# Nineteen of 22 units by seven products, the second pass's sums and the last tile's end on VectorE

### Which function is being tuned?

```python
x = x + _layernorm(_L0_attn_ref(_layernorm(x, axis=-1), w_gate, w_up, w_down), axis=-1)
x = x + _layernorm(_L0_ffn_ref(_layernorm(x, axis=-1), W_gate, W_up, W_down), axis=-1)

def _L0_attn_ref(x, w_gate, w_up, w_down):      # I = 1376, k = I / 2
    s = silu(einsum('bsh,ih->bsi', x, w_gate))
    _, idx = top_k(-abs(s), k)                  # the k smallest of each row become zero
    s = s with s[row, idx] = 0
    s = s * einsum('bsh,ih->bsi', x, w_up)
    return einsum('bsi,hi->bsh', s, w_down)

def _L0_ffn_ref(x, W_gate, W_up, W_down):
    return (silu(x @ W_gate.T) * (x @ W_up.T)) @ W_down.T
```

### What does the change do?

- The number of plain units in the first pass goes from 4 to 3, so unit 3 goes by seven products; the down product of tile 15 (at D15) follows the third unit instead of the fourth.
- VectorE forms the second pass's four sums of x, which GpSimd formed; the left operand of unit 12 is split after the seventh down tile rather than the fifth.
- For the very last tile, VectorE subtracts the mean itself, and then multiplies by the reciprocal deviation and adds the residual in one instruction for each half; before, GpSimd formed a bias, ScalarE normalised each half, and VectorE added.
- Round the last selection (tile 15), the order of the queues of SyncE, ScalarE, VectorE and GpSimd is another: the selection comes ahead of the x tiles' statistics and of most right operands on VectorE, the copy of its result (move_h) ahead of unit 1's stores, and the x tiles XE are normalised and moved one unit later.

```diff
     PSEQ = [1, 2, 3, 6, 5, 4, 7]
-    PLAIN = 4
+    PLAIN = 3
...
         guess_done, unit_done, step_done = map(sem, ("guess_done", "unit_done", "step_done"))
-        half_done = sem("half_done")
+        half_done, ycentred = map(sem, ("half_done", "ycentred"))
...
-        D15 = 4
+        D15 = 3
...
         R_AT = {2: (1,), 3: (2,), 5: (3,), 6: (6, 5), 7: (4, 7)}
-        LEFT_AT = {3: JC, 4: JC + 1}
+        SUM_AT = {5: TSEQ[:2], 6: TSEQ[2:]}
+        LEFT_AT = {3: JC, 6: JC + 1}
...
         XE = range(XT2 - S_TILES, XT2 - GT)
-        X_MOVED_AT = dict(enumerate(XE))
+        X_MOVED_AT = {u + 1: a for u, a in enumerate(XE)}
+        XU = {PLAIN + 1: XE[3]}
...
                     load_left(v)
+                    if v == PLACES.index("a"):
+                        load_down()
...
                     load_tile(1, 0)
+                if u == 1:
+                    move_h(TILES - 1)
...
                 if u == 1:
-                    move_h(TILES - 1)
...
                     load_res(TILES - 1)
-                elif u == 3:
-                    load_down()
...
                     store(TILES - 1)
+                elif u == D15 + 2:
...
                 q = b % 4
-                if b < XT2 - 1:
-                    nc.scalar.activation(y_bank(b)[:, :], y_bank(b)[:, :], ACT.Identity, bias=ybias[:, q:q + 1],
-                                         scale=yrstd[:, q:q + 1]).then_inc(ynorm_done, 1)
-                    return
-                for i in range(2):
-                    cols = slice(i * HALF, (i + 1) * HALF)
-                    nc.scalar.activation(ylast[:, cols], y_bank(b)[:, cols], ACT.Identity, bias=ybias[:, q:q + 1],
-                                         scale=yrstd[:, q:q + 1]).then_inc(ynorm_done, 1)
+                nc.scalar.activation(y_bank(b)[:, :], y_bank(b)[:, :], ACT.Identity, bias=ybias[:, q:q + 1],
+                                     scale=yrstd[:, q:q + 1]).then_inc(ynorm_done, 1)
...
                 act.wait_ge(m_done, M_AT[u, 1])
+                if u == 3:
+                    act.wait_ge(h_moved, 64 * TILES)
...
             count(last, 4)
+            left_hi(2)
+            count(last, 5)
...
             right_hi(0, 5)
-            left_hi(2)
             silu_quad(1, 0)
-            count(last, 5)
...
             right_hi(0, 4)
-            left_hi(3)
...
             split_h_hi(last)
-            left_hi(4)
-            silu_quad(3, 0)
-            silu_quad(3, 1)
+            left_hi(3)
             right_hi(0, 7)
+            normalise_y(last)
...
                 silu_gate0(u)
-                if u == 4:
-                    normalise_y(last)
...
                     tile_hi(S_TILES + r + 2, 1)
-                normalise_y(TILES + S_TILES + r)
+                if r < S_TILES - 1:
+                    normalise_y(TILES + S_TILES + r)
...
                     dve.wait_ge(xres_in[b % 2], 16 * (b // 2 + 1))
-                if b == XT2 - 1:
-                    for i in range(2):
-                        cols = slice(i * HALF, (i + 1) * HALF)
-                        dve.wait_ge(ynorm_done, b + i + 1)
-                        nc.vector.tensor_tensor(res_buf(b)[:, cols], ylast[:, cols], res_buf(b)[:, cols],
-                                                ALU.add).then_inc(half_done, 1)
-                    return
...
+
+            def last_y():
+
+                b = XT2 - 1
+                q = b % 4
+                nc.vector.tensor_scalar(ylast, y_bank(b)[:, :], ymv[:, q, 0:1], None,
+                                        ALU.subtract).then_inc(ycentred, 1)
+                dve.wait_ge(lastres_in[b % 2], 16)
+                dve.wait_ge(ycentred, 1)
+                dve.wait_ge(yr_done, b + 1)
+                for i in range(2):
+                    cols = slice(i * HALF, (i + 1) * HALF)
+                    nc.vector.scalar_tensor_tensor(res_buf(b)[:, cols], ylast[:, cols], yrstd[:, q:q + 1],
+                                                   res_buf(b)[:, cols], ALU.mult, ALU.add).then_inc(half_done, 1)
...
-            def right_sum(i):
+            def right_sum(g, i):
...
                 if i == TSEQ[0]:
-                    for a in (TILES + S_TILES - 2, TILES + S_TILES - 1):
+                    for r in (S_TILES - 2, S_TILES - 1):
+                        a = TILES + S_TILES * g + r
                         dve.wait_ge(x_moved[POS[a] % 2], 64 * (moved(a) // 2 + 1))
-                    dve.wait_ge(g_done, 3 * TILES)
+                    if g == 0:
+                        dve.wait_ge(g_done, 3 * TILES)
+                    else:
+                        dve.wait_ge(m_done, UNIT_AT[JC - 1])
                 else:
-                    dve.wait_ge(r_sum[0], TSEQ.index(i))
-                if i == 7:
+                    dve.wait_ge(r_sum[g], TSEQ.index(i))
+                if (g, i) == (0, 7):
...
                 b11, b12, b21, b22 = (x_quad(k, half).bitcast(F32) for k in range(2) for half in range(2))
-                p, q = {5: (b12, b11), 6: (b22, right_sum_at(0, 5)), 4: (right_sum_at(0, 6), b21), 7: (b22, b12)}[i]
-                nc.vector.tensor_tensor(right_sum_at(0, i), p, q, ALU.subtract).then_inc(r_sum[0], 1)
+                p, q = {5: (b12, b11), 6: (b22, right_sum_at(g, 5)), 4: (right_sum_at(g, 6), b21), 7: (b22, b12)}[i]
+                nc.vector.tensor_tensor(right_sum_at(g, i), p, q, ALU.subtract).then_inc(r_sum[g], 1)
...
                 dve.wait_ge((silu0_done, silu1_done)[half], u + 1)
-                if u in (0, 3):
-                    dve.wait_ge(h_moved, 64 * (TILES - 1 + u // 3))
+                if u == 0:
+                    dve.wait_ge(h_moved, 64 * (TILES - 1))
...
             for i in TSEQ:
-                right_sum(i)
+                right_sum(0, i)
             h_quad(0, 1)
-            x_stats(XE[0])
             find_below(last)
-            x_normalise(XE[0])
...
             y_stats(last - 1)
+            find_flag(last)
+            left_lo(2)
+            select(last)
+            swap_h(last)
+            x_stats(XE[0])
+            h_quad(1, 0)
+            x_normalise(XE[0])
+            h_quad(1, 1)
+            add_residual(last - 1)
+            right_lo(0, 6)
             x_stats(XE[1])
-            left_lo(2)
+            right_lo(0, 5)
             x_normalise(XE[1])
-            find_flag(last)
-            right_lo(0, 6)
-            select(last)
-            right_lo(0, 5)
-            swap_h(last)
-            add_residual(last - 1)
-            h_quad(1, 0)
-            h_quad(1, 1)
+            right_lo(0, 4)
+            h_quad(2, 0)
+            split_h_lo(last)
+            h_quad(2, 1)
             left_lo(3)
-            right_lo(0, 4)
+            right_lo(0, 7)
             x_stats(XE[2])
-            h_quad(2, 0)
+            y_stats(last)
             x_normalise(XE[2])
-            h_quad(2, 1)
-            split_h_lo(last)
-            left_lo(4)
-            x_stats(XE[3])
-            h_quad(3, 0)
-            x_normalise(XE[3])
-            h_quad(3, 1)
-            right_lo(0, 7)
+            add_residual(last)
...
                     left_lo(u + 1)
-                if u == D15:
-                    y_stats(last)
+                if u in XU:
+                    x_stats(XU[u])
                 sum_u4(u)
+                if u in XU:
+                    x_normalise(XU[u])
+                if u == JC - 1:
+                    tile_lo(0, 0)
                 gate1(u)
-                if u == D15:
-                    add_residual(last)
...
                     split_pair_lo(k)
-                if u == JC - 1:
-                    tile_lo(0, 0)
...
                 y_stats(TILES + r)
+                for i in SUM_AT.get(r, ()):
+                    right_sum(1, i)
...
                 y_stats(TILES + S_TILES + r)
-                add_residual(TILES + S_TILES + r)
+                if r < S_TILES - 1:
+                    add_residual(TILES + S_TILES + r)
+            last_y()
...
                 nc.gpsimd.tensor_tensor(yrstd[:, q:q + 1], yvar[:, q:q + 1], half[:, :], ALU.pow).then_inc(yr_done, 1)
+                if b == XT2 - 1:
+                    return
...
-
-            def right_sum(i):
-
-                if i == TSEQ[0]:
-                    pool.wait_ge(m_done, UNIT_AT[JC - 1])
-                    for a in (XT2 - 2, XT2 - 1):
-                        pool.wait_ge(x_moved[POS[a] % 2], 64 * (moved(a) // 2 + 1))
-                elif i != 7:
-                    pool.wait_ge(r_sum[1], TSEQ.index(i))
-                b11, b12, b21, b22 = (x_quad(k, half).bitcast(F32) for k in range(2) for half in range(2))
-                p, q = {5: (b12, b11), 6: (b22, right_sum_at(1, 5)), 4: (right_sum_at(1, 6), b21), 7: (b22, b12)}[i]
-                nc.gpsimd.tensor_tensor(right_sum_at(1, i), p, q, ALU.subtract).then_inc(r_sum[1], 1)
...
             y_rstd(last - 1)
-            for a in XE[1:3]:
-                x_rstd(a)
+            x_rstd(XE[1])
             left_sums(PLAIN)
```

(10 more changed lines are left out.)

### What did one profiled run look like?

How to read it: one execution, slowest core, us unless ns; L and a number is a source line. 1 busy time by engine, 2 the same in 40 slices (tenths; PEclk the granted TensorE clock), 3 DMA queues, 4 the chain that set the end, 5 groups by cost and what they waited for, 6 DMA issues and landing times.

```text
span 723.3 us, 9783 instructions
## 1 busy us (share of the span) xinstructions
PE 710.0 (98%) x3193; PEld 596.5 (82%) x3193; DVE 569.3 (79%) x980; ACT 380.0 (53%) x594; POOL 246.5 (34%) x372
## 2 busy tenths in 40 slices
PE   8999999999999999999999999999999999999996
PEld 7888788888888888888888888878877888877885
DVE  7789788889889888896889489987777898876342
ACT  5886577666666756667563234433344333323231
POOL 0422223332222332223241156613456665621001
PEclk9999999999999999999999999999999999999999
DMA  8641424333455344554322986345752533334441
GB/s 272 202 111 62 97 70 99 63 82 89 108 128 112 85 96 91 129 118 101 106 89 61 226 254 194 102 139 133 210 138 78 156 117 117 100 101 140 143 136 44
DMA packets 126214, 88.56 MB, mean 122 GB/s; under 512 B 66416, under 2 KB 106608, under 8 KB 126160
## 3 DMA queue, kind: packets, MB, share of 16 engines
q1 hardware_dynamic: 126160, 87.91, 45.0%
HBM read 49.87 MB, written 18.87 MB: 95 GB/s over the span
## 4 chain that ended last, share of the span: by engine, by line
PE 71%; DVE 8%; issue 7%; POOL 6%; ACT 5%; DMA 2%; SPq 0%; DVEq 0%; POOLq 0%; ACTq 0%
PE gu_ps L804 13%; PE y_ps L745 13%; PE gu_ps L731 11%; PE tr_ps L804 10%; PE tr_ps L731 8%; PE gu_ps L826 5%; PE tr_ps L826 4%; PE gu_ps L779 3%; PE tr_ps L779 3%; ACT junk L928 2%; POOL move L1769 1%; DMA stage<-in_L_attn_w_gate 1%; POOL yrstd L1753 1%; DVE below L1363 1%; POOL thr L1772 1%
## 5 line engine op out<-in xcount | busy, mean ns | idle before, releaser
L928 ACT ACTIVATE junk<-absv,thr 128x1383 bf16<-128x1383 f32 x96 | 139.1, 1449 | 42.9 <-POOL thr L1772 42.1
L745 PE MATMUL y_ps<-down_hi,hT 128*128 128x512 f32 x352 | 109.0, 391 | 0.0
L1769 POOL TENSOR_SCALAR move<-sgn 128x1 f32<-128x1 f32 x80 | 42.4, 530 | 107.6 <-ACT junk L928 107.5
L745 PEld LDWEIGHTS y_ps<-down_hi,hT 128*128 128x128 f32 x352 | 66.1, 188 | 14.4
L745 PE MATMUL y_ps<-down_lo,hT 128*128 128x512 f32 x176 | 69.3, 394 | 0.4 <-DVE hT L1273 0.4
L731 PE MATMUL gu_ps<-gate_hi,xT 128*128 128x460 f32 (+1 forms) x232 | 67.5, 372 | 0.0
L731 PE MATMUL gu_ps<-up_hi,xT 128*128 128x460 f32 (+1 forms) x232 | 67.2, 371 | 0.0
L1753 POOL TENSOR_TENSOR yrstd<-yvar,half 128x1 f32<-128x1 f32 x32 | 22.3, 696 | 91.8 <-DVE yvar L1282 91.7
L731 PEld LDWEIGHTS gu_ps<-gate_hi,xT 128*128 128x128 f32 x232 | 43.9, 189 | 4.9
L731 PEld LDWEIGHTS gu_ps<-up_hi,xT 128*128 128x128 f32 x232 | 43.6, 188 | 5.1
L1746 POOL TENSOR_TENSOR xrstd<-xvar,half 128x1 f32<-128x1 f32 x32 | 22.9, 715 | 68.6 <-DVE xvar L1245 68.5
(11 more groups left out here) (312 smaller groups left out, 1890.2 us busy)
## 6 DMA issues: line engine op xcount, KB each, us to landing
absv<-prod SPq DMA_DIRECT2D x64, 176.0 KB, 3.4
h_scratch<-prod SPq DMA_DIRECT2D x38, 256.0 KB, 2.8
xin<-x_scratch SPq DMA_DIRECT2D x18, 256.0 KB, 3.0
xres<-in_L_attn_x SPq DMA_DIRECT2D x16, 256.0 KB, 3.6
x_scratch<-xres SPq DMA_DIRECT2D x16, 256.0 KB, 2.8
xg_even<-xin SPq DMA_DIRECT2D x64, 64.0 KB, 2.5
up_lo<-h_scratch SPq DMA_DIRECT2D x8, 512.0 KB, 3.7
up_hi<-h_scratch SPq DMA_DIRECT2D x8, 512.0 KB, 4.3
```

The costliest lines, as they stand in the source:

```text
L745: last = nc.tensor.matmul(y_ps[:, :], h, w[:, c, :], start=(c == 0 and i == 0), stop=(c == JC - 1 and i == 2))
L928: nc.scalar.activation(junk[:, 0:I + PAD], absv[:, q, A0 - PAD:A0 + I], ACT.Sign, bias=thr[:, q:q + 1], scale=-1.0, accum_out=sgn[:, q:q + ...
L1769: stepped(nc.gpsimd.tensor_scalar(move[:, :], sgn[:, q:q + 1], sgn[:, q:q + 1], float((WINDOW - 1) ** 2) + 0.5, ALU.mult, ALU.is_gt))
```

### How fast was the old version?

| what | before |
|---|---|
| time, median of 3 runs (725.26 to 725.48) | 725.38 us |
| the profiled execution | 725.1 us |
| its span | 723.3 us |
| TensorE busy (PE) | 710.0 us, 98% |
| VectorE busy (DVE) | 569.3 us, 79% |
| ScalarE busy (ACT) | 380.0 us, 53% |
| GpSimd busy (POOL) | 246.5 us, 34% |
| mean granted TensorE clock | 0.998 |

### What was predicted before the run?

TensorE, busy 98% of the span, was taken to bound the kernel; 1.4 + 1.0 + 0.6 - 0.2 = 2.8 us saved, 725.4 to 722.6 us, range 721.6 to 724.8; faster by over 0.2% had 0.78.

### What happened to the run time?

Change in run time: -0.37%.

The time went from 725.32 us (725.05 to 725.48, six runs) to 722.47 us (722.03 to 723.45, six runs): the ratio is 0.9963, with an interval from 0.9953 to 0.9973, and 2.85 us less. The profiled execution of the kernel after took 722.52 us with a span of 720.7 us, against 725.1 and 723.3 us before.

A forecast was written before the change was run, and what follows sets the result against it.

The forecast's parts named there:

- The unit: Fourth unit of the first pass: eight products to seven, 48 matmuls to 42, 1.4 us less TensorE work, 0.2 us new wait allowed.
- Its condition: At the last tile's down product, needed 9 us sooner: the new orders end its split within about 1 us of the need.
- The forecast's way to slower: Loads hold the last selection's copy, split moves 3 of 9 us, TensorE waits 6 us: about 728.6 us; slower 0.08.
- The second pass's start: TensorE's 0.9 us wait for the last residual: VectorE gains four sums, loses a left split and GpSimd's competition; 0.6 us gained.
- The tail: Last tile after the final product: VectorE subtracts the mean while the power runs, multiplies and adds behind it; about 1.0 us less.

### Why was the prediction right, and where its terms were not?

**The main cause.** The kernel became 2.85 us faster (0.9963, 0.9953 to 0.9973) because three stretches of TensorE's path became shorter, each by a part of the change of its own: the fourth unit by seven products with its orders gave 0.6 us (a lead of 0.57 us at the second down tile of the first pass, with this part alone), the second pass's sums on VectorE gave 0.9 to 1.1 us, and the last tile's y on VectorE 0.85 to 0.90 us. The three make 2.3 to 2.6 us, which agrees with the traces' 723.3 - 720.7 = 2.6 us and with the measured interval of 2.0 to 3.4 us. These sizes are read from traces; by their times the three runs with one part alone were 1.0, 0.7 and 0.6 us faster (724.34, 724.64 and 724.74 us against 725.3), each with an interval some 1.3 us wide. The forecast was 722.6 us and the time 722.47, but two of its three terms were mis-sized, one up and one down, so that its closeness is in part luck.

**The unit: forecast 1.4 us less 0.2 of new wait, measured 0.6.** The 42 matmuls for 48 are there. But seven units by seven products took 485.51 + 1.40 - 419.40 = 67.5 us before, 9.64 each, and the eight after took 486.30 - 408.61 = 77.7 us, 9.71 each, 0.6 us more in all. The down product ahead of them took 0.15 us more. VectorE, which in such a unit has eight instructions on TensorE's banks and their sums and a left split, was busy for 90% of either stretch (60.6 of 67.5 us, 69.7 of 77.7), and TensorE slipped behind it at two places. VectorE's timeline after, and TensorE's:

```profile
428.72 0.55 DVE L1247 TENSOR_SCALAR xin<-xin,xmv,xrstd 128x512 f32<-128x512 f32 x1 [0.30 <-POOL xrstd L1755]
...
429.94 0.65 DVE L1486 TENSOR_TENSOR gate_lo_raw<-tr_ps,gate_lo_raw 128x512 f32<-128x512 f32 x1
...
435.46 2.34 DVE L1423 TENSOR_TENSOR up_lo<-up_lo_raw,up_hi 128x1792 fp32r<-128x1792 f32 x1
```

```profile
430.11 1.03 PE L808 MATMUL tr_ps<-up_hi,xg_odd 128*128 128x512 f32 x2
...
436.21 1.56 PE L808 MATMUL gu_ps<-xT,xg_odd 128*128 128x512 f32 x6
437.85 0.50 PE L808 MATMUL gu_ps<-up_hi,up_lo 128*128 128x512 f32 x1
```

TensorE lost 0.4 us at the sum that begins at 429.94 (two matmuls in 1.03 us, for 0.62 elsewhere; with the unit alone a wait of 0.53 us stands there) and 0.3 us at the left split (0.1 at the same place before). Ahead of that sum stands the fourth x tile's normalisation, which the change's orders put into the second unit by seven products: VectorE waited 0.30 us for GpSimd's power of that tile, and from there to the end of the left split it had no gap of more than 0.14 us. Earlier in the same unit it had stood idle for 1.15 us. So the place of that tile's work has a part in the loss; no run moved it elsewhere, and how large that part is stays open.

Then the first down tile starts 1.18 us earlier, but part of that is the new place of its split on VectorE: a wait of 0.57 us ahead of it is gone. At the second down tile a wait of 0.71 us comes in its place, since that tile's split follows VectorE's last work on the last unit, and that came only 0.5 us earlier (its last product began at 489.06 for 489.59 us). So 0.54 us are left. What the forecast had wrong here is that it counted TensorE's saved matmuls as time, and priced no wait for the unit but the one at the last selection's down product.

**Its condition held.** The forecast had the last selection's split end within about 1 us of the need, and allowed 0.2 us of wait at its down product. The split ended 0.8 us behind that product's start; the profile after shows no wait of more than 0.2 us there, and 0.15 us more for that product. What makes it so is the order in SyncE's queue: with the copy of the selection's result put back behind two stores and a move of x, 4.7 us later in that queue, TensorE waited 2.80 us and the one run took 726.76 us, slower than before. The forecast's way to slower was this late copy, with loads ahead of it and 6 us of wait.

**The second pass's start: forecast 0.6 us at the wait for the last residual, measured 0.9 to 1.1 us at another place.** The forecast gave no working for its 0.6 us. That wait of 0.92 us before is 1.00 us after. What went is a wait of 1.06 us ahead of the eighth down tile, whose split on VectorE ran beside GpSimd's sums. The timelines before, of VectorE and of GpSimd:

```profile
536.52 2.02 DVE L1419 TENSOR_TENSOR gate_lo<-gate_lo_raw,gate_hi 128x1792 fp32r<-128x1792 f32 x1 [0.86 <-ACT gate_hi L1003]
538.47 3.76 DVE L1520 TENSOR_TENSOR h_two<-up_hi,h_two 128x1024 fp32r<-128x1024 f32 x2
```

```profile
534.05 2.42 POOL L1785 TENSOR_TENSOR gate_lo_raw<-xg_even 128x1024 f32<-128x1024 f32 x1
536.55 4.26 POOL L1785 TENSOR_TENSOR gate_lo_raw<-xg_even,gate_lo_raw 128x1024 f32<-128x1024 f32 x1
```

and VectorE after:

```profile
535.35 1.56 DVE L1528 TENSOR_TENSOR h_two<-up_hi,h_two 128x1024 fp32r<-128x1024 f32 x2 [0.21 <-ACT h_two L1051]
...
537.88 1.23 DVE L1441 TENSOR_TENSOR gate_lo_raw<-xg_even 128x1024 f32<-128x1024 f32 x1
```

The same split takes 3.76 us beside GpSimd's sum and 1.56 without it, a pair of right-operand splits 4.44 and 2.35, and one of the sums 2.42 us on GpSimd and 1.23 on VectorE. VectorE took on 4 x 1.23 = 4.9 us and got 2.2 + 2.1 = 4.3 us back, so its queue is hardly longer (its busy time grew by 1.3 us, from 569.3 to 570.6, with this part alone), and the split that TensorE waited for is done before it is needed. The rival, that the left split's new place did it, falls: with that split back at its old place and the rest of the change kept the time was 722.07 us, and with the split late and nothing else changed the one run took 726.02 us, 0.6 more than the kernel before beside it. The Trainium skill, in "SBUF — State Buffer", section "Who interferes with whom", says that a VectorE instruction with two inputs in SBUF contends with a GpSimd instruction that reads SBUF, over ports that are an exclusive lock. This trace agrees: VectorE's left split, which began 0.03 us before GpSimd's second sum, kept its 2.02 us (2.03 after, without such a sum), that sum took 4.26 us for 2.42, and VectorE's tile split behind it took 3.76 us for 1.56. The forecast named this competition, but looked for its price at one wait, the last one in the stage; the row of another wait, of 1.06 us, stood beside it.

**The tail: forecast 1.0 us, measured 0.85 to 0.90.** The mechanism is as forecast: VectorE subtracts the mean while GpSimd raises the power, and GpSimd's bias and ScalarE's pass are gone from between. The stretch from the last row of matmuls to the end of the span went from 6.57 to 5.67 us, and to 5.72 us with this part alone. The forecast's 1.0 us counted the gap ahead of VectorE's last two instructions, which went from 1.06 to 0.13 us; they themselves became longer, 0.88 us for both halves instead of 0.81.

**What stays open.** By their times alone the runs with the sums (0.9994, 0.9985 to 1.0003) and with the last tile's y alone (0.9992, 0.9983 to 1.0001) cannot be told from no change; their sizes rest on one trace each, and on the same stretch in the other traces. The wait for the last residual, 0.9 to 1.3 us, remains in every kernel, and what would shorten it wasn't tried. The orders round the last selection were run with the unit by seven products only, so their own share of its 0.6 us isn't shown.

### What carries over to other kernels?

Work taken off the busiest engine is worth what its neighbour leaves of it: when VectorE is busy for 90% of a unit, as here, compare where both stand at the next hand-over before counting matmuls as time. When VectorE and GpSimd both read two operands from SBUF, count what each loses beside the other: here VectorE took on 4.9 us of GpSimd's sums and got 4.3 us back. And if a product is to come earlier, look first at the queue that issues the copy it needs, since one call moved in that queue made 726.8 us of 722.5 here.

### What did the runs show of the hardware that was not expected?

With the last selection's copy issued late, a wait of 2.80 us of TensorE cost 1.56 us more behind it: the granted clock was 0.50 from 403.9 to 407 us, the 1.2 GHz level, and 33 matmuls took 9.26 us instead of 7.70. Behind waits of 0.7 and 1.0 us in the kernel after, the granted clock was 1.00, the 2.4 GHz level, and so it was behind one of 1.51 us near 88 us. The stretches behind the first two (from and to, length, busy us and instructions of TensorE, its weight loads, VectorE, ScalarE and GpSimd, then the granted clock, the DMA share and GB/s):

```profile
494.70:497.00 2.30, 2.24 (x10) 1.90 (x11) 2.23 (x5) 0.81 (x2) 0.96 (x1) 1.00 0.60 164
557.30:560.00 2.70, 2.69 (x12) 2.24 (x13) 2.40 (x4) 0.64 (x1) 0.91 (x2) 1.00 0.87 244
```

GpSimd's smallest instructions became longer beside VectorE as well: in the kernel after, its bias of one column took 0.26 us at 533.29, where VectorE stood idle, and 1.94 us at 539.61, where VectorE ran one of the sums and a right-operand split.
